# Four up-projections of a shared expert, ahead of the routed experts' loop instead of behind it

### What is the reference?

```python
def relu2(x):
    r = jnp.maximum(x, 0.0)
    return r * r
...
xe = jnp.zeros((E, CAP, D), flat.dtype).at[e_flat, pos].set(flat[tok], mode='drop')
h = relu2(jnp.einsum('ecd,ehd->ech', xe, up_w))
ye = jnp.einsum('ech,edh->ecd', h, down_w)
gathered = ye[e_flat, jnp.minimum(pos, CAP - 1)]
gathered = jnp.where(valid[:, None], gathered, 0.0) * topk_w.reshape(-1)[:, None]
routed = gathered.reshape(T, K, D).sum(axis=1).reshape(B, S, D)
shared = relu2(hidden_states @ shared_up_w.T) @ shared_down_w.T
return routed + shared
...
x = x + jnp.tanh(g_ffn[0]) * _L0_ffn_ref(_layernorm(x, axis=-1), ...)
x = x + jnp.tanh(g_xattn[1]) * _L1_xattn_ref(_layernorm(x, axis=-1), ctx_2048, ctx_2048, ...)
```

### What does the change do?

The four blocks 12 to 15 are computed directly before the loop, behind the third down-projection. ScalarE's relu and square of them move with them, in the same order, and the loop's first up-projection waits for all 16 blocks to be read out of PSUM instead of 12. The last down-projection, its copies out and everything else stay where they were.

```diff
 def ffn0_pe_later(e, w, G, M):
 
-    w.wait_ge(G.er, E0)
-    hidden(e, w, G, M, 12, 13, 14, 15)
     w.wait_ge(G.ey, E0)
     down(e, w, G, M, 3)
...
     down(e, w, G, M, 2)
+
+    hidden(e, w, G, M, 12, 13, 14, 15)
     w.wait_ge(M["w_e"], 16 * EARLY)
     w.wait_ge(G.late, 16 * (PLACES - EARLY))
     for x in range(E0 + 2):
...
             w.wait_ge(G.er, y - 1)
-            w.wait_ge(G.relu, 4 * (NGRP - 1))
+            w.wait_ge(G.relu, 4 * NGRP)
...
 def ffn0_act_later(e, w, G, M):
 
-    relu_squared(e, w, G, M, 12, 13, 14, 15)
     copied_out(e, w, G, M, 12, 14)
...
     copied_out(e, w, G, M, 8, 12)
+    relu_squared(e, w, G, M, 12, 13, 14, 15)
     keys = keys_spread(e, w, G, B, M, d, 1)
```

### Where does the old version spend its time?

One profiled execution on the slowest core, in us unless ns is written; L12 is line 12 of the kernel. 1 busy time (PEld: TensorE's weight loads), 2 busy tenths in 40 slices (PEclk: granted clock), 3 DMA queues, 4 the chain that ended last, 5 costly groups with the idle time before them and its releaser, 6 DMA issues.

```text
span 744.9 us, 13620 instructions
## 1 busy us (share of the span) xinstructions
PE 659.0 (88%) x4737; PEld 344.3 (46%) x4738; DVE 528.7 (71%) x1252; ACT 379.2 (51%) x630; POOL 322.5 (43%) x337
## 2 busy tenths in 40 slices
PE   3889999999999999988834888899978899999996
PEld 1233333333333336767512344444523367777763
DVE  3789988899898489646167899998844763333336
ACT  2048787887778544345413666676612113444420
POOL 3625345353202010377367878752100035777630
PEclk9999999999999999999965889999999999999999
DMA  6924434454420350066546688998550012222237
GB/s 153 198 81 115 113 97 121 117 137 143 115 65 26 112 190 14 11 214 188 161 123 165 172 186 217 222 206 206 154 160 29 2 33 66 87 88 87 69 109 258
DMA packets 106362, 93.23 MB, mean 125 GB/s; under 512 B 25205, under 2 KB 92954, under 8 KB 106104
## 3 DMA queue, kind: packets, MB, share of 16 engines
q1 hardware_dynamic: 93600, 67.67, 33.8%
q0 software_dynamic: 8352, 18.74, 9.3%
q10 hardware_dynamic: 4344, 5.97, 3.0%
HBM read 50.63 MB, written 16.01 MB: 89 GB/s over the span
## 4 chain that ended last, share of the span: by engine, by line
PE 54%; DVE 14%; issue 9%; POOL 8%; DMA 7%; SPq 4%; ACT 2%; POOLq 0%; ACTq 0%; DVEq 0%
PE O L447 10%; PE S L404 10%; PE ST L1547 6%; POOL spare L268 5%; DVE mx L566 4%; SPq L165 3%; DMA QS<-mxT 2%; PE ST L1473 2%; PE M L1564 2%; PE S L1564 2%; PE ST L412 2%; PE M L496 2%; DMA PX<-xn,TI 2%; PE M L489 1%; PE M L472 1%
## 5 line engine op out<-in xcount | busy, mean ns | idle before, releaser
L566 DVE TENSOR_REDUCE mx<-S 128x2 f32<-128x512 f32 x384 | 250.2, 682 | 34.2 <-PE S L404 32.7
L319 ACT ACTIVATE PX<-ST 128x1024 f32<-128x1024 f32 x192 | 195.9, 1022 | 86.4 <-PE ST L412 84.8
L404 PE MATMUL S<-QS 62*128 62x256 bf16 (+1 forms) x768 | 152.2, 294 | 39.1 <-DVE mx L566 30.2
L412 PE MATMUL ST<-QS 64*128 64x256 bf16 (+1 forms) x768 | 141.8, 279 | 5.5 <-DMA QS<-mxT 5.4
L447 PE MATMUL O<-PX,VA 128*32 128x256 f32 x1536 | 124.0, 396 | 0.3 <-DMA VA<-in_val 0.2
L404 PEld LDWEIGHTS S<-QS 62*128 62x128 bf16 (+1 forms) x768 | 48.7, 98 | 157.2 <-DVE mx L566 102.5
L268 POOL DMA_INDIRECT spare<-ye,GI x64 | 67.2, 1050 | 25.2 <-issue 12.6
L412 PEld LDWEIGHTS ST<-QS 64*128 64x128 bf16 (+1 forms) x768 | 54.0, 97 | 21.8 <-issue 9.0
L1658 POOL DMA_INDIRECT PX<-xn,TI x39 | 39.7, 1019 | 55.2 <-DVE K1n L1847 39.7
L247 POOL TENSOR_TENSOR X<-X,rd 128x256 f32<-128x256 f32 x16 | 11.6, 726 | 112.5 <-ACT rd L328 112.5
L786 POOL DMA_INDIRECT PX<-xn,TI x32 | 34.1, 1066 | 53.5 <-DVE spare L1183 44.1
(11 more groups left out here) (302 smaller groups left out, 1100.3 us busy)
## 6 DMA issues: line engine op xcount, KB each, us to landing
QS<-QKs SPq DMA_DIRECT2D x177, 128.0 KB
EGU<-in_ew SPq DMA_DIRECT2D x16, 256.0 KB, 2.9
xn<-spare SPq DMA_DIRECT2D x8, 512.0 KB, 6.0
ye<-QKc SPq DMA_DIRECT2D x32, 128.0 KB, 2.3
VA<-in_val SPq DMA_DIRECT2D x16, 256.0 KB, 4.0
spare<-yt SPq DMA_DIRECT2D x16, 256.0 KB, 6.3
Cb<-in_ctx SPq DMA_DIRECT2D x31, 128.0 KB, 2.7
on<-OS SPq DMA_DIRECT2D x27, 128.0 KB
```

The source lines that it names most:

```text
L319: e.activation(M["PX"][pair % 4][:, :], M["ST"][pair % 2][:, :], ACT.Exp, scale=A.scale).then_inc(A.exp, 1)
L404: got = e.matmul(M["S"][n % 2][:, 256 * a:256 * a + 256], QS[:, 0, 128 * a:128 * a + 128], QS[:, 1, :], start=True, stop=True)
L412: got = e.matmul(M["ST"][(NP * t + k // 2) % 2][:, 512 * u + 256 * a:512 * u + 256 * a + 256], QS[:, 1, 128 * a:128 * a + 128], QS[:, 0, : ...
L566: e.tensor_reduce(M["mx"][b % 2][:, :, A.row_of_max(head)], M["S"][n % 2][:, :].rearrange("p (a s) -> p a s", a=2), AX.X, ALU.max, negate= ...
```

### How fast was the old version?

| what | value |
|---|---|
| median of 3 runs | 748.79 us (745.75 to 749.52) |
| the profiled execution's own time | 746.97 us |
| its span in the profile | 744.9 us |
| PE / VectorE / ScalarE / GpSimd busy | 659.0 / 528.7 / 379.2 / 322.5 us |
| first transposes of the loop on PE | 313.96 us |
| PE busy from 314.00 to 358.80 us (the loop) | 39.54 of 44.80 us |
| GpSimd busy in the same stretch | 29.68 us |
| PE busy from 358.80 to 374.60 us (behind the loop) | 14.27 of 15.80 us |
| PE busy from 374.60 to 404.00 us, granted clock | 8.67 of 29.40 us, 0.54 |
| VectorE busy from 404.00 to 470.00 us | 60.97 of 66.00 us |

### What did the forecast say?

The path was taken to run through GpSimd's gathers, opening attention after the last expert's store. Entering the loop 7.9 us later, less 6 recovered, gave 1.9 us: 748.8 + 2 = about 751 us, predicted 751.0, between 747.5 and 755.0.

### Faster or slower?

The edit cost 0.76% of the run time.

With 19 runs of each kernel the changed one takes 754.63 us in the median (750.09 to 763.55) and the one before 749.52 us (745.41 to 752.66). The ratio is 1.0076, with a 95% interval of 1.0053 to 1.0099, which on 749.52 us is slower by 5.7 us, between 4.0 and 7.4. (The two medians themselves lie 5.1 us apart; the ratio compares fast runs alone, and leaves out the changed kernel's slow one of 763.55 us.) The profiled execution of the changed kernel took 752.45 us, its span is 750.4 us against 744.9.

What follows compares the result with a forecast made beforehand.

Steps and rivals of the forecast that it cites:

- the old place was free: Behind the routed loop, the four up-projections' 7.13 us on PE fill slack before the next attention; removing them should return nothing.
- the loop would start 7.9 us later: Before the loop, ScalarE must relu and square the last block, ending at 322.4 instead of entering the loop at 314.53 us.
- the gathers' lateness would pay some of it back: In the loop, PE's waits for gathered rows, 4.0 us of matmuls and 8.6 of weight loads, let it recover 4.0 to 8.6.
- the ninth gather would slip only to about 321.6 us: In the loop, eight gathers run ahead; the ninth, issued at 320.29, slips only to about 321.6, so rows have landed.
- the loop recovers about 6 us: In the loop, ScalarE's pace of 1.10 us per expert where nothing is late suggests about 6 us of recovery.
- from the loop's end to the first gather: Between loop and next attention: the loop ends 1.9 us later and attention's gathers start that much later, with nothing to absorb it.
- all 8.6 us came back: Strongest case for the other side: the loop recovers all weight-load waits and ends 0.7 us earlier, giving about 747 us.
- hardly any recovery: Case in which the loop recovers hardly any of its waits for gathered rows: 755 to 756 us.

### Why was the prediction right in its mechanism and wrong in its size?

**What was forecast, and what came.** The forecast was 2 us more, 751.0 us, with a chance of 0.27 for slower by over 0.5%. The change costs 5.7 us by the ratio of 1.0076 (interval 1.0053 to 1.0099); the medians are 754.63 us against 749.52. The time lies within the stated 747.5 to 755.0 us, near its end, and on the side that was given the smaller chance. The direction was forecast rightly, and the cost was put at little more than a third of what it is.

**The main cause.** The four up-projections stand ahead of the routed loop, where everything waits for them, and delay it by more than the loop can make up. ScalarE enters the loop 7.7 us later, counted from the loop's first gather, and the loop gives back 4.4 us of them. The last expert's matmul is 3.2 us later, the first gather of the next attention 5.1 us, and PE's first matmul there 4.4 us. In all four kernels traced with four blocks ahead of the loop (the changed one, the one with the blocks in both places, and two that issue the transfers for the next attention's keys elsewhere) PE's first matmul of attention comes 76.1 to 77.2 us after the loop's first gather; in all four with none or two it comes after 71.4 to 72.8 us. The means are 76.7 and 71.9 us, and these 4.9 us are most of the 5.7. The delay is still there at the last of that attention's gathers, over 120 us on: 184.8 to 185.0 us after the loop's first gather in those with four blocks ahead, 178.9 to 181.2 in the others.

**That the old place was free: right, as far as the times can tell.** It was argued that the 7.1 us behind the loop lay in the shadow of the last store and of GpSimd's gathers. With the four blocks left out altogether the time was 747.91 us, a ratio of 0.9988 (0.9963 to 1.0014), and PE's wait before the attention grew by 7.1 us. With them computed in both places, the attention started as late as in the changed kernel (its first gather 59.0 and 59.5 us after the loop's). In the one execution traced without the blocks PE's first matmul of attention came 1.2 us sooner than before, which is inside what the times leave open. So the new place makes the delay, and emptying the old one buys nothing that these runs can measure. The Trainium skill, page "Perfetto Trace Analysis", section "Optimization Strategies", advises to optimize the engines that block the critical path while the matmul engine is idle. The trace bears it out for this tail: taking 7.1 us of work off PE itself only lengthened its wait by as much.

**That the loop would start 7.9 us later: right.** ScalarE's relu and square of the last block had to end first. It entered the loop 8.0 us later in the profiled executions, or 7.7 us counted from the loop's first gather, which itself came 0.35 us later.

**That the gathers' lateness would pay some of it back: right, and nonlinear.** The loop's recorded waits for gathered rows, 8.6 us of the weight loads and 4.0 us of the matmuls, are gone. It was also said that the ninth gather would slip only to about 321.6 us. It slipped to 322.33, as it waited 2.0 us for PE's transposes, and still nobody had to wait for its rows. With only two blocks ahead, the loop was entered 4.2 us later and its last matmul came 0.1 us later. So by the traces the first four microseconds were free, and the next 3.4 us, with the third and fourth block, came through almost whole, as 3.2 us. The time of that kernel, 1.0026 (0.9999 to 1.0053), agrees with it and would agree with half of the loss too.

**The step that failed: that the loop recovers about 6 us.** This term of the sum measured 4.4 us, and less in the other pairs: 3.6 us with the blocks in both places against the kernel before, and 3.1 us between the original and the changed kernel when the sixteen transfers that prepare the next attention's keys were taken away from the last store in both. The 6 us were read off a pace of 1.10 us per expert where nothing is late, and no sum was given for what would be late once the gathers are not. From ScalarE's entry to the last expert's matmul the loop took 43.5 us in the kernel before, and 39.1 to 39.9 us in all five kernels with two or four blocks ahead. That is what it takes when it hardly waits for gathers, and against the kernel before it bounds the recovery at 3.6 to 4.4 us. What paces it then is first of all PE: it runs one expert every 1.10 us without a gap between its matmuls, and was busy for 38.0 of the loop's 41.2 us in the changed kernel (39.6 of 44.8 before). What came on top were waits for VectorE, 1.9 us of PE's time instead of 0.7. Of these, 0.53 us followed VectorE's own wait for a store of four experts back to land (it waited 2.8 us in five such waits, the kernel before has none), and 0.94 us followed another of these waits by a detour: SyncE could request a block of the next attention's input only behind the delayed store, and ScalarE waited 0.8 us for that block. The DMA engines were busy to a share of 0.98 from 328 to 333 us, after 0.12 and 0.36 in the ten microseconds ahead of that, where the kernel before had spread the same stores, reloads of weights and gathers at 0.79, 0.83 and 0.57. That this crowding is what made the stores late is argued from the traces; no run takes it away.

**The step that was missing: from the loop's end to the first gather.** It was taken to stay 5.0 us (358.06 to 363.07). It was 6.9 us, as the last store landed after 3.66 us instead of 2.06. So 7.7 us of delay less 4.4 of recovery and 1.9 us more here make the 5.1 us at the first gather of attention, instead of 1.9. How the delay splits between the two steps varies: with the blocks in both places this stretch was 5.6 us and the last store landed after 1.93, but the loop had ended 0.8 us later. With the keys' transfers taken away from the last store it was 3.8 us in the changed kernel and in the one before, and the whole difference, 4.5 us, already stood at the last expert's matmul. The times of these two, 1.0086 (1.0048 to 1.0124) and 0.9998 (0.9967 to 1.0028), still differ as the original pair does. So the recovery is the step that counts. The gathers of attention started 2.5 and 1.9 us sooner in these two, and neither time fell measurably. What took that back was not isolated; in the changed kernel 1.4 us of it were lost before PE's first matmul of attention, and all of it by the attention's last gather (184.8 against 184.9 us after the loop's first).

**The bounds of the sum.** If all 8.6 us came back, the terms give 748.8 - 0.7 = 748.1 us; the other microsecond down to the 747 us stated for that case had no term. With nothing recovered they give 748.8 + 7.9 = 756.7 us, and even the 755 to 756 us stated for hardly any recovery lie at or beyond the end of the stated range.

**PE's clock is not the reason.** PE waits longer before the attention now, but from PE's first matmul there on, its mean granted clock was 0.50, 0.75 and 0.74 in three stretches of 20 us, against 0.50, 0.76 and 0.75 in the kernel before, and it was 1.00 in the loop in both. With the blocks left out the mean granted clock over the runs was 0.960 and the time that of the kernel before, which had 0.965; with them in both places it was 0.965 and the kernel was slower all the same.

### What carries over to other kernels?

Work that stands in a shadow is free, and moving it ahead of what the path waits for costs its whole length there, less the slack of the new place; so ask of the new place what waits behind it, before asking what the old place gains. Slack in front of a loop is a bounded stock: by the traces two blocks were absorbed here and the next two were paid for, and a half step of the move shows where it ends. The waits recorded for one releaser don't say how much its removal returns, because a loop that is freed of one limit is paced by the next. So price the next limit: take the loop's pace where nothing is late, add the waits that come from elsewhere, and expect new ones. Here 8.6 us of waits of the weight loads and 4.0 us of the matmuls returned 3.6 to 4.4 us.

### What did the runs show of the hardware?

- One 128 KB store, the loop's last, landed after 1.7 to 3.9 us: 3.92 us when ScalarE had begun to issue eight transfers 1.9 us ahead of it, 3.66 us in the changed kernel, 2.06 us in the kernel before, 1.69 and 1.68 us with the keys' transfers taken away from it. With the blocks in both places it landed after 1.93 us, though those transfers were issued around it as in the changed kernel, so their presence alone does not fix the landing. The Trainium skill, page "DMA: Bandwidth & Descriptors", section "Issuing engines are not separate DMA queues", states that transfers started by ScalarE, SyncE or GpSimd run on the same 16 DMA engines and interleave. The landings fit that.
- GpSimd issued most of the loop's gathers 1.30 us apart, in both kernels. PE can take an expert every 1.10 us, so it catches up with the gathers in the course of 32 experts, as in the kernel before, unless enough rows are fetched ahead, as in the changed kernel, where nobody waited for them.
- The attention's gathers started 1.9 and 2.5 us sooner when other transfers were moved into their time, and the measured time did not fall. The intervals are 0.3 and 0.4% wide to each side, 2.3 and 2.9 us, so that a gain of that size is not excluded, only not seen.
